# Two attentions of a decoder-like tower: weight sums, signs, exponentials and copies in another sequence, fillers on TensorE, and a weight split placed beside the last experts

### Which function is being tuned?

```python
def bit_linear(x, W):                       # first attention
    s = clip(mean(abs(W)), EPS)
    return x @ (clip(round(W / s), -1, 1) * s).T
q = act_quant(heads(bit_linear(xq, Wq)))    # k and v likewise
scores = einsum('bhtd,bhsd->bhts', q, k) / sqrt(D)
w = act_quant(softmax(scores))
y = act_quant(einsum('bhts,bhsd->bhtd', w, v))
h = h + act_quant(bit_linear(y, Wp))
...
probs = softmax(where(causal, einsum('bhqd,bhkd->bhqk', q, k) * SCALE, min))   # second attention
h = h + einsum('bhqk,bhkd->bhqd', probs, v) @ Wo
```

### What was edited?

In the first attention ScalarE sums the first two weight matrices before any sign pass, and the copies for the experts move behind the exponential. VectorE makes the first thresholds earlier, sums the third matrix before it looks for the first head maximum, and quantises the values before it multiplies queries by keys. GpSimd's second subtraction waits until the products are folded. TensorE issues bf16 fillers (`early_warm`) between its early steps. In the second attention the transposes of the second tile move behind the first products of the first tile, the first exponential comes before the copy of the second queries, and small activations on a spare column stand ahead of the exponentials and behind them. The split of the output weights moves from the end of the experts into their last two pairs, into the memory that the query, key and value weights have left. The text is cut; definitions that only move and the layout of memory are left out.

```diff
+        with ExitStack() as raw_scope:
+            o1_hi = sb("o1_hi", [P, KC, C], F32R, raw_scope)
+            sb("o1_between", [P, KC * (QKV1 - C)], F32, raw_scope)
+            o1_lo = sb("o1_lo", [P, KC, C], F32R, raw_scope)
...
+                if e == 1:
+                    pool.wait_ge(qk_done, 3)
...
             abs_sum(0)
-            for n in range(2):
-                side(0, n)
             abs_sum(1)
-            for n in range(2):
-                side(1, n)
+            for m in range(2):
+                for n in range(2):
+                    side(m, n)
...
             main_high(0)
             main_high(1)
             abs_sum(3)
-            rest_high(0)
...
             for n in range(2):
                 side(3, n)
-            rest_high(1)
-            act.wait_ge(ld_small, 32)
-            act.copy(rw_hi[:], router_raw[:]).then_inc(rw_hi_ready, 1)
             for k in range(KC):
                 act.wait_ge(tern_done, k + 1)
                 act.copy(A["tern_p"][:, k, :], tern_bank(k)[:]).then_inc(tern_ready, 1)
             exp(0, A["sc"][:, 2], A["sc"][:, 3])
+            rest_high(0)
+            rest_high(1)
+            act.wait_ge(ld_small, 32)
+            act.copy(rw_hi[:], router_raw[:]).then_inc(rw_hi_ready, 1)
...
+                else:
+                    act.wait_ge(w1_ready, KC)
+                    i = p - 2 - KC
+                    act.copy(half_of(L["o_hi"], i), half_of(o1_raw, i)).then_inc(o1h_ready, 1)
...
             hidden_high(UNITS - 1)
-            act.wait_ge(up_done, UNITS)
-            act.copy(L["o_hi"][:], o1_raw).then_inc(o1h_ready, 1)
+            act.activation(spare1[:], neg_half[:], ACT.Exp)
...
-            for t in range(TILES):
-                f_high(t)
+            def kv_out(t):
                 act.wait_ge(qkv1_done, 2 * t + 1)
                 act.copy(L["kv"][:, t, :], tb(t, 3)[:, 0:2 * KV * D]).then_inc(kv1_ready, 1)
+
+            def q_out(t):
                 act.wait_ge(qkv1_done, 2 * t + 2)
                 act.activation(L["q"][:, t, :], tb(t, 2)[:], ACT.Copy, scale=float(D) ** -0.5).then_inc(q1_ready, 1)
-            for t in range(TILES):
-                n = 2 * t + 2
-                exp(2 + t, L["sc"][:, 2, t, 0:n], L["sc"][:, 3, t, 0:n])
-                xt_high(6 + t)
+
+            kv_out(0)
+            f_high(0)
+            q_out(0)
+            kv_out(1)
+            exp(2, L["sc"][:, 2, 0, 0:2], L["sc"][:, 3, 0, 0:2])
+            q_out(1)
+            f_high(1)
+            xt_high(6)
+            exp(3, L["sc"][:, 2, 1, 0:4], L["sc"][:, 3, 1, 0:4])
+            act.activation(spare1[:], neg_half[:], ACT.Silu)
+            xt_high(7)
...
+            def early_warm(count, spare_bank=bank[6]):
+                ones_b = onesf[:].bitcast(BF16)
+                for _ in range(count):
+                    pe.matmul(spare_bank[:, 0:TOK], ones_b[:, 0:P], ones_b[:, 0:TOK], start=True, stop=True)
+
             pe.wait_ge(con_ready, 1)
+            early_warm(5)
             pe.wait_ge(ld_bias, 16)
             pe.matmul(bank[7][:], onesf[0:1, :], bias_row[:], start=True, stop=True).then_inc(bias_done, 1)
+            early_warm(2)
             pe.wait_ge(ld_tok, 16)
             pe.wait_ge(by_pos_ready, 1)
             for t in range(TILES):
...
+            early_warm(26)
             weight_total(0, bank[3][:, 0:1])
+            early_warm(16)
+            weight_total(1, bank[7][:, 0:1])
             pe.wait_ge(con_ready, 6)
             quantised_transposes(0)
-            weight_total(1, bank[7][:, 0:1])
+            early_warm(4)
             pe.wait_ge(qxt_ready, 1)
             project(0, 0, 0)
+            early_warm(8)
             project(0, 1, 0)
             quantised_transposes(1)
             pe.wait_ge(qxt_ready, 2)
@@ -741,6 +770,7 @@
                 for t in range(TILES):
                     project(2, n, t)
             weight_total(3, bank[5][:, 0:1])
+            early_warm(8, bank[1])
...
             warm_up(2, bank[3], WARM[1])
-            for t in range(TILES):
-                transposes(4 + t, L["xn"], t)
-            keep_warm(bank[3], FILL)
+            transposes(4, L["xn"], 0)
+            keep_warm(bank[3], 5)
             pe.wait_ge(w1_ready, KC)
             for t in range(TILES):
                 for dst, a, b in ((tb(t, 3)[:, 0:QKV1 - C], C, QKV1), (tb(t, 2)[:], 0, C)):
                     pe.wait_ge(xt_hi_ready, 5 + t)
                     high_products(dst, t, lambda k: w1_hi[:, k, a:b], lambda k: w1_lo[:, k, a:b])
+                    if (t, a) == (0, C):
+                        transposes(5, L["xn"], 1)
                     pe.wait_ge(xt_ready, 5 + t)
                     low_products(dst, t, lambda k: w1_hi[:, k, a:b]).then_inc(qkv1_done, 1)
...
-                pe.wait_ge(o1_ready, 1)
+                pe.wait_ge(o1_ready, 2)
...
             moments(1)
+            weight_scale(0, bank[3][:, 0:1])
             token_scale(0)
             token_round(0)
-            weight_scale(0, bank[3][:, 0:1])
+            weight_scale(1, bank[7][:, 0:1])
             o.mark(normalised(0, 1, A["xn"]), 1)
+            transposed_out(0)
             token_scale(1)
-            transposed_out(0)
             token_round(1)
-            weight_scale(1, bank[7][:, 0:1])
...
-            largest(0, 0)
             transposed_out(1)
             dve.wait_ge(ld_att[2], 16)
             dve.tensor_reduce(A["asum"][:, 2:3], big_raw[:, 2 * KC * C:3 * KC * C], AX, ALU.add, apply_absolute_value=True
                               ).then_inc(abs2_done, 1)
+            largest(0, 0)
+            weight_scale(2, bank[3][:, 0:1])
             largest(0, 1)
-            weight_scale(2, bank[3][:, 0:1])
             head_scales(0)
             head_round(0, q16_ready)
             largest(1, 0)
             largest(1, 1)
             head_scales(1)
             head_round(1, k16_ready)
+            largest(2, 0)
+            largest(2, 1)
+            weight_scale(3, bank[5][:, 0:1])
+            head_scales(2)
+            head_round(2, v16_ready)
+
+            o.mark(dve.tensor_scalar(sh[:, 5], g3[:, 0], float(D) ** -0.5, None, ALU.mult))
...
             dve.wait_ge(q16_ready, TILES)
             dve.wait_ge(k16_ready, TILES)
             key_products(0, k16)
-            largest(2, 0)
-            largest(2, 1)
-            head_scales(2)
-            head_round(2, v16_ready)
...
-            weight_scale(3, bank[5][:, 0:1])
             for n, by in enumerate((0.5, 0.5 / 127.0)):
                 o.mark(dve.tensor_scalar(A["swp"][:, n:n + 1], A["sw"][:, 3:4], by, None, ALU.mult))
             dve.wait_ge(k_swapped, 32)
             key_products(1, A["swapped"][0])
             dve.wait_ge(qk_done, 2)
             two = prod16.rearrange("p t a c (h d) -> p (t a c h) d", h=H)
-            o.mark(dve.tensor_tensor(fold16, two[:, :, 0:D // 2], two[:, :, D // 2:D], ALU.add))
-            o.settle()
+            dve.tensor_tensor(fold16, two[:, :, 0:D // 2], two[:, :, D // 2:D], ALU.add).then_inc(qk_done, 1)
+            dve.wait_ge(qk_done, 3)
             o.mark(dve.tensor_reduce(sc[:, 0].rearrange("p t s h -> p (t s h)"), fold16, AX, ALU.add))
...
+                else:
+                    i = p - 2 - KC
+                    dve.wait_ge(o1h_ready, i + 1)
+                    dve.tensor_tensor(half_of(L["o_lo"], i), half_of(o1_raw, i), half_of(L["o_hi"], i).bitcast(F32),
+                                      ALU.subtract).then_inc(o1_ready, 1)
...
             xt_low(5)
-            dve.wait_ge(o1h_ready, 1)
-            dve.tensor_tensor(L["o_lo"][:], o1_raw, L["o_hi"][:].bitcast(F32), ALU.subtract).then_inc(o1_ready, 1)
```

More of the change, by code:

```diff
@@ L128, in tower @@
         neg_half = sb("neg_half", [P, 1])
+        spare1 = sb("spare1", [P, 1])
         onesf = sb("onesf", [P, P])
@@ L223, in tower @@
         with ExitStack() as s:
-            L["o_hi"] = sb("o1_hi", [P, KC, C], F32R, s)
-            L["o_lo"] = sb("o1_lo", [P, KC, C], F32R, s)
+            L["o_hi"], L["o_lo"] = o1_hi, o1_lo
+            sb("before_xn2", [P, 2 * KC * C], F32, s)
             L["xn"] = sb("xn2", [P, TILES, C], F32, s)
@@ L1132, in _ @@
             head_round(1, k16_ready)
-            dve.wait_ge(q16_ready, TILES)
-            dve.wait_ge(k16_ready, TILES)
-            key_products(0, k16)
             largest(2, 0)
             largest(2, 1)
+            weight_scale(3, bank[5][:, 0:1])
             head_scales(2)
@@ L1158, in sum_values @@
                 return dve.tensor_tensor(dst[:, t, :], prod[:, t, 0, :], prod[:, t, 1, :], ALU.add)
-            weight_scale(3, bank[5][:, 0:1])
+            dve.wait_ge(q16_ready, TILES)
+            dve.wait_ge(k16_ready, TILES)
+            key_products(0, k16)
             for n, by in enumerate((0.5, 0.5 / 127.0)):
```

### What did one profiled run look like?

One profiled execution on the slowest core, in us unless ns is written; L12 is line 12 of the kernel. 1 busy time (PEld: TensorE's weight loads), 2 busy tenths in 40 slices (PEclk: granted clock), 3 DMA queues, 4 the chain that ended last, 5 costly groups with the idle time before them and its releaser, 6 DMA issues. The chain is left out here.

```text
span 314.4 us, 4542 instructions
## 1 busy us (share of the span) xinstructions
PE 264.0 (84%) x1730; PEld 231.0 (73%) x1731; DVE 243.4 (77%) x441; ACT 144.2 (46%) x233; POOL 15.7 (5%) x32
## 2 busy tenths in 40 slices
PE   7158313686998999999999998969999999999993
PEld 2124100675997989999999997857899998999862
DVE  2919996889569799989988786868746896787683
ACT  2585563000474466556564333421127765475540
POOL 0300700001000000000000003100000000000000
PEclk9999857697999999999999999996999999999999
DMA  6930159980312573563530029067000000000002
GB/s 254 415 141 0 34 161 379 444 352 0 135 68 96 207 298 121 211 255 120 202 101 3 0 67 429 40 238 298 0 0 2 0 3 2 0 0 3 0 2 67
DMA packets 6567, 40.47 MB, mean 129 GB/s; under 512 B 1169, under 2 KB 1425, under 8 KB 5266
## 3 DMA queue, kind: packets, MB, share of 16 engines
q1 hardware_dynamic: 6546, 40.18, 33.5%
HBM read 39.13 MB, written 0.52 MB: 126 GB/s over the span
## 5 line engine op out<-in xcount | busy, mean ns | idle before, releaser
L832 PE MATMUL bank<-s_xt_hi,s_gu_hi 128*128 128x256 f32 x120 | 33.6, 280 | 0.0
L833 PE MATMUL bank<-s_xt_lo,s_gu_hi 128*128 128x256 f32 x120 | 33.5, 279 | 0.0
L834 PE MATMUL bank<-s_xt_hi,s_gu_lo 128*128 128x256 f32 x120 | 33.5, 279 | 0.0
L945 PE MATMUL bank<-s_xf_hi,s_f_hi 128*128 128x256 f32 x128 | 31.4, 284 | 0.1
L945 PE MATMUL bank<-s_xf_hi,s_f_lo 128*128 128x256 f32 x128 | 31.2, 282 | 0.0
L457 ACT CAST s_xt_hi<-bank 128x512 fp32r<-128x512 f32 x10 | 5.9, 587 | 49.2 <-PE bank L653 39.2
L686 PE MATMUL bank<-s_had 128*128 128x256 f32 x141 | 21.9, 312 | 7.8 <-DVEq L1209 7.8
L686 PEld LDWEIGHTS bank<-s_had 128*128 128x128 f32 x141 | 20.4, 217 | 9.0 <-DVEq L1209 8.7
L945 PEld LDWEIGHTS bank<-s_xf_hi,s_f_hi 128*128 128x128 f32 x128 | 24.1, 188 | 0.7 <-ACT s_xf_hi L604 0.3
L945 PEld LDWEIGHTS bank<-s_xf_hi,s_f_lo 128*128 128x128 f32 x128 | 24.1, 189 | 0.4
L1449 DVE TENSOR_TENSOR s_f_lo<-s_ffn_raw,s_f_hi 128x1024 fp32r<-128x1024 f32 x16 | 19.6, 1223 | 5.5 <-ACT s_f_hi L586 5.5
(11 more groups left out here) (247 smaller groups left out, 707.3 us busy)
## 6 DMA issues: line engine op xcount, KB each, us to landing
s_moe_raw<-moe_gu SPq DMA_DIRECT2D x16, 768.0 KB, 5.9
s_ffn_raw<-ffn_w SPq DMA_DIRECT2D x4, 2048.0 KB, 11.1
s_moe_raw<-moe_dn SPq DMA_DIRECT2D x8, 768.0 KB, 4.3
s_big_raw<-att_w SPq DMA_DIRECT2D x4, 1024.0 KB, 8.4
s_big_raw<-down_w SPq DMA_DIRECT2D x1, 4096.0 KB, 25.7
s_l_raw<-l_w SPq DMA_DIRECT2D x1, 2560.0 KB, 15.2
out<-s_h SPq DMA_DIRECT2D x4, 128.0 KB, 2.3
s_tok_w<-tok_w SPq DMA_DIRECT2D x1, 256.0 KB, 2.8
```

Source lines behind the costliest of these rows:

```text
L832: pe.matmul(dst, w_hi, xt_hi[:, k, :], start=(k == 0), stop=False)
L833: pe.matmul(dst, w_hi, xt_lo[:, k, :], start=False, stop=False)
L834: last = pe.matmul(dst, w_lo, xt_hi[:, k, :], start=False, stop=(k == KC - 1))
L945: pe.matmul(tb(j, n)[:, 0:TOK], M[w][j][:, k, n * P:(n + 1) * P], M["xf_hi"][:, k, :], start=(w == "w_hi" and k == 0), stop=False)
```

### How long did it take before?

| | before |
|---|---|
| time, median of 3 (lowest to highest) | 317.85 us (316.34 to 318.35) |
| profiled execution, its own time | 316.2 us |
| its span | 314.4 us |
| mean granted TensorE clock | 0.95 of full speed |
| TensorE matmul busy | 264.0 us (84%) |
| VectorE busy | 243.4 us (77%) |
| ScalarE busy | 144.2 us (46%) |
| GpSimd busy | 15.7 us (5%) |

### What was expected?

Where the change acts, a chain between VectorE and ScalarE was taken to bound the kernel, TensorE mostly waiting. 317.85 - 8.4 (first attention) - 4.1 (second attention) + 0.3 (split) = 305.6, stated as 305.5 us, range 301.5 to 311.

### Faster or slower?

Faster: a run takes 3.3% less time than it did.

| | before | after |
|---|---|---|
| time, median | 318.09 us | 306.97 us (306.42 to 307.88) |
| ratio to before, 95% interval | | 0.9665 (0.9622 to 0.9707) |
| profiled execution: its time, its span | 316.2, 314.4 us | 307.88, 306.1 us |
| mean granted TensorE clock | 0.95 | 0.957 |
| VectorE busy | 243.4 us | 240.9 us |

The change took 11.1 us off the median.

The account below looks back on a forecast made before the run.

Parts of the forecast that it names:

- The first attention brings the softmax sum forward by 8.4 us: First attention: reordered sums, signs and products bring the softmax sum near 42.4 us, 8.4 us earlier.
- The third matrix's signs: First attention, ScalarE: the third signs should start near 21.8 instead of 27.18 us.
- the threshold for the first signs: First attention: a threshold ready about a microsecond earlier, helping the second pair of signs start some 3.5 us sooner.
- The first key product loses its collision with GpSimd, 2.2 us: First attention, VectorE: the first key product should no longer collide with GpSimd, 3.40 against 1.22 us, another 2.2.
- The second attention gives 4.1 us: Second attention: an earlier query copy (1.7 us) and a shorter wait for the exponential (2.4) together give 4.1 us.
- the wait for the exponential: Second attention, VectorE: the 2.75 us wait loses the second query copy and a table load; about 0.3 remains, 2.4 gained.
- the earlier first queries: Second attention: query copy about 1.7 us earlier, as first tile's products no longer wait for the second tile's transposes.
- The table load: Second attention: the table load (1.28 us) should leave VectorE's wait for the exponential.
- The experts follow at the same distance and lose 0.3 us to the split: Experts: they and their loads follow the earlier softmax sum; the output weights' split, mostly hidden by TensorE, is charged 0.3 us.
- Keeping TensorE awake counts as nothing: TensorE: keeping it awake was counted as nothing beyond the other terms.
- The way to a slower end: 26 fillers delay first threshold 3 us, splitting costs 4 us in last experts, clock falls: about 323 us; chance of slower 0.05.

### Why was the prediction right?

The prediction was 305.5 us in a range of 301.5 to 311; measured were 306.97 us, after 318.09. The main cause of the outcome is the shorter chain of VectorE and ScalarE in the first attention: with that part of the change alone the kernel took 310.46 us, 7.6 of the 11.1 us, and with the whole change but for the early fillers on TensorE it took 306.33. The second attention's part alone gave 2.35 us (315.74).

- *The first attention brings the softmax sum forward by 8.4 us.* Right: 8.1 in the profiles (50.80 to 42.70), by the steps that were named. The third matrix's signs were to start 5.4 us earlier and started 4.4 earlier; between them and the softmax sum 3.0 us were to go and 3.7 went. The 4.4 belong to one late execution: the threshold for the first signs was forecast a microsecond earlier and came at the same time, 12.81 us, because TensorE waited 0.42 us for the token weights and then spent 3.60 us on the 26 fillers ahead of the first weight total. In the four other traced kernels with these fillers they took about 3.0, the threshold came at 11.07 to 11.45 us, and the first signs started at 11.69 to 12.08 without waiting for it; without the fillers they started at 12.22.
- *The first key product loses its collision with GpSimd, 2.2 us.* Right, and on the path: with the product put back ahead of the values and GpSimd's wait taken away, it took 3.40 instead of 1.22 us again and the kernel 309.2 us, 2.2 more. The Trainium skill, on the page "SBUF — State Buffer", section "Who interferes with whom", says that a VectorE operation with two inputs in fast memory contends with a GpSimd operation that reads it, and that the ports they share are an exclusive lock. The trace of that run agrees: GpSimd's first subtraction started there at 28.67 us and takes 2.35 when alone, so it would end near 31.0, and the product, started at 28.70, waiting until then and needing 1.22, would end near 32.2; it ended at 32.1.
- *The second attention gives 4.1 us.* Right, 4.7 in the profiles: 2.45 from the wait for the exponential, which fell from 2.75 to 0.30 us (2.4 were forecast), and 1.5 from the earlier first queries (1.7 were forecast). Whether these came earlier by the later transposes or because the split of the output weights left this stretch was not tried. The table load (1.28 us) is not gone but stands where ScalarE is idle. The Trainium skill, on the page "ScalarE: Activation LUTs", section "What ACT_TABLE_LOAD costs", gives 1283 ns for a load plus a drain of 1380 ns. The trace of before agrees on the load and not on the drain: the load began at 206.75 us, 0.02 after the operation ahead of it ended, and the exponential at 208.04, when the load had just ended; the measurement decides.
- *The experts follow at the same distance and lose 0.3 us to the split.* This is the term that was mis-sized: 4.7 us in the profiles instead of 0.3. Between the softmax sum and the end of the experts 4.7 of the 8.1 us were lost in the profiled execution. 0.8 went ahead of the second tile's statistics; the cause is open, but in all five kernels with early fillers that stretch was 0.3 to 0.9 us longer than in the three without. About 1.6 went ahead of the router's scores, in products that ran for 3.4 us at a granted clock of 0.50, the level of 1.2 GHz; without the early fillers that stretch took 7.84 us, as before (7.79), and not 9.36. The last 2.3 were lost in the experts: from the router's scores to the first statistics behind them, 106.75 us before and 109.08 after. There the one column of scratch memory moved the expert weights by 32 bytes, and 256-column matmuls went from 116.9 to 119.7 ns from start to start. With the column placed so that all addresses were those of before, the stretch took 107.78 us, 1.3 less, and the kernel 304.92. What is left of the stretch, 107.78 against 106.81 with the first attention's part alone, both at 117 ns, is 1.0 us and goes with the second attention's part, most likely the output split; the split by itself was not tried.
- *Keeping TensorE awake counts as nothing.* Right for the time: without early fillers the kernel took 306.33 us (304.33 to 307.72), which is not told apart from 306.97. In the profiles they go with the longer stretch ahead of the router's scores. The softmax sum of the first attention hardly shows them: it began at 40.96 to 42.70 us in four kernels with them and at 41.48 without.
- *The way to a slower end*, in which the fillers delay the first threshold by 3 us, the split costs 4 us and the clock falls, had its parts in places where something was lost, but far too large: the first threshold came no later than before (12.81 us against 12.84), about 1.0 went in the experts beside the split, and 1.6 by the clock.

The total came out closer than its parts suggest, and that is luck: 4.4 us of loss were not forecast, and a larger gain than the traces of the pair show made up for most of it. By the profiled pair alone the gain was 8.3 us, by the medians 11.1. A sum taken from one trace holds for that execution: the one of before was among the quickest of its kernel (316.2 us against a median of 318.09), the one of after the slowest of its own (307.88 against 306.97). The early part varies most. With the order of before the softmax sum began at 50.80 us, and at 52.41 in the kernel that has the second attention's part alone; with the new order it began at 40.96 to 42.70 in five kernels, latest in the changed kernel's own trace. So the first attention gave 8.1 to 11.5 us, depending on the two executions that are compared.

### What carries over to other kernels?

Where two engines alternate, look at each idle time for the one small result that ends it, and ask what could run in that gap that is needed anyhow; here two sums of about 2 us, moved into gaps of 3.6 and 3.3 us, and one product taken out of another engine's way made 6.6 of the 8.1 us in the first attention (4.4 up to the third signs, 2.2 in the product). Put a small allocation where it moves nothing: a scratch column ahead of matmul operands cost 1.3 us of the experts' time in this kernel. Compare more than one trace before a difference of a microsecond is given a cause: the late first threshold of one execution was in none of the four others with the same fillers. And measure work that only keeps an engine awake by leaving it out.

### What did the runs show of the hardware?

- Addresses alone changed the step of the 256-column matmuls of the experts: 116.9 ns at the addresses of before, 119.7 when the weights lay 32 bytes further, 118.3 at 64 bytes, 117.0 back at the old addresses. The tokens that these matmuls stream, in the memory laid out ahead of the spare column, stayed where they were. What in the memory makes the difference stays open.
- The lower clock level came back in the middle of dense work. In the kernel after, fillers that ran mostly at the lower level (20 in 4.14 us) were followed by 3 us at a granted clock of 1.00, 2.2 of them with the router's 16-column products, and then the first expert's 256-column products ran at 0.50 for 3.4 us, 213 ns each instead of 120. TensorE was busy nearly all the time (10.56 of the 10.60 us of these three stretches).
- A short VectorE operation can pay for a long one on GpSimd: in the kernel after, the 128x2 operation of the head scales took 1.02 instead of 0.23 us and ended at 32.39 us, where GpSimd's subtraction, started at 30.02 and lasting 2.35, ended at 32.37.
